# A mixture-of-experts kernel: one weight scaling and the row normalisation go to ScalarE, and GpSimd's step is reordered

**Profiler page.** One profiled execution on the slowest core, in us unless ns is written; L12 is line 12 of the kernel. 1 busy time (PEld: TensorE's weight loads), 2 busy tenths in 40 slices (PEclk: granted clock), 3 DMA queues, 4 the chain that ended last, 5 costly groups with the idle time before them and its releaser, 6 DMA issues. The chain is left out here.

```text
span 1114.5 us, 25515 instructions
## 1 busy us (share of the span) xinstructions
PE 983.5 (88%) x7566; PEld 822.3 (74%) x7567; DVE 822.2 (74%) x1563; ACT 579.3 (52%) x906; POOL 814.8 (73%) x910
## 2 busy tenths in 40 slices
PE   5959988899898888898988992799999999999995
PEld 4847877788787778787877882677777777777763
DVE  6859878888888888888887865457676666757663
ACT  3667676666675766676665740343433333343341
POOL 2218777888797888797878864278888888878763
PEclk9979999999999999999999996899999999999998
DMA  8164748575658485667566627774233232322231
GB/s 246 14 210 156 270 153 264 183 248 174 229 176 269 155 264 168 228 187 252 172 220 205 195 92 254 241 235 119 44 52 51 44 57 39 56 43 49 39 45 19
DMA packets 92201, 170.46 MB, mean 153 GB/s; under 512 B 19952, under 2 KB 69360, under 8 KB 83824
## 3 DMA queue, kind: packets, MB, share of 16 engines
q1 hardware_dynamic: 57296, 133.00, 34.5%
q0 software_dynamic: 24048, 26.23, 14.3%
q10 hardware_dynamic: 10800, 10.52, 3.1%
HBM read 136.91 MB, written 41.19 MB: 160 GB/s over the span
## 5 line engine op out<-in xcount | busy, mean ns | idle before, releaser
L723 PE MATMUL acc<-wh,pt_hi 128*128 128x256 f16 x768 | 211.2, 275 | 2.8 <-DVE pt_lo L1112 2.8
L971 ACT ACTIVATE hf<-tp,b_cols 128x256 f32<-128x256 f32 (+1 forms) x312 | 116.1, 459 | 187.4 <-PE tp L806 183.3
L724 PE MATMUL acc<-wh,pt_hi 128*128 128x256 f16 x768 | 211.2, 275 | 0.0
L725 PE MATMUL acc<-wh,pt_lo 128*128 128x256 f16 x768 | 211.1, 275 | 0.0
L567 POOL DMA_INDIRECT rows_dram<-rows,slot x64 | 161.3, 2520 | 38.6 <-POOL rows L559 26.4
L639 POOL DMA_INDIRECT out<-y_sb,yidx x71 | 118.9, 1674 | 92.2 <-issue 42.8
L820 PE MATMUL acc<-w_sb,h_hi 128*128 x568 | 170.9, 379 | 5.1 <-issue 3.8
L892 ACT ACTIVATE pt_hi<-tp 128x1024 f16<-128x1024 f32 x96 | 96.2, 1022 | 144.8 <-PE tp L707 144.4
L804 PE MATMUL tp<-x_hi,w_sb 128*128 128x256 f16 (+1 forms) x624 | 162.2, 265 | 2.6 <-DVE x_lo L1345 2.5
L806 PE MATMUL tp<-x_down,w_sb 128*128 128x256 f16 (+1 forms) x624 | 162.3, 265 | 0.0
L805 PE MATMUL tp<-x_lo,w_sb 128*128 128x256 f16 (+1 forms) x624 | 161.9, 265 | 0.0
(11 more groups left out here) (170 smaller groups left out, 1953.9 us busy)
## 6 DMA issues: line engine op xcount, KB each, us to landing
adj_sb<-in_adj SPq DMA_DIRECT2D x64, 1024.0 KB
x_late<-in_L_ffn_W SPq DMA_DIRECT2D x32, 512.0 KB
wsplit_dram<-wsp SPq DMA_DIRECT2D x32, 512.0 KB, 2.9
w_sb<-wsplit_dram SPq DMA_DIRECT2D x32, 512.0 KB, 5.6
xs<-rows_dram ACTq DMA_DIRECT2D x32, 260.0 KB, 3.5
wsp<-in_L_ffn_W POOLq DMA_DIRECT2D x32, 256.0 KB
x<-in_x SPq DMA_DIRECT2D x32, 128.0 KB, 2.5
out<-x SPq DMA_DIRECT2D x32, 128.0 KB, 2.3
```

Of the source, the lines that this page charges most:

```text
L723: pe.matmul(o, pt_hi[g][:, cols], wh[:, j, 0, :], start=(j == 0), stop=False)
L724: pe.matmul(o, pt_hi[g][:, cols], wh[:, j, 1, :], start=False, stop=False)
L725: m = pe.matmul(o, pt_lo[g][:, cols], wh[:, j, 0, :], start=False, stop=False)
```

**Old kernel.**

| what | before |
| --- | --- |
| median of 3 runs (lowest, highest) | 1116.82 us (1110.28, 1117.27) |
| the profiled execution: its time, its span | 1116.05 us, 1114.5 us |
| mean granted TensorE clock | 0.957 |
| busy over the span: TensorE, VectorE, ScalarE, GpSimd | 88%, 74%, 52%, 73% |
| busy in 400 to 550 us (attention stage), TensorE, VectorE, ScalarE, GpSimd | 134.36, 127.87, 99.51, 126.28 us of 150 |
| busy in 760 to 1114 us (experts), TensorE, VectorE, ScalarE, GpSimd | 338.42, 223.22, 128.38, 273.18 us of 354 |

**Computes.**

```python
x = x + gnn(_layernorm(x), adj, W, a)                      # gnn: softmax over masked leaky scores, times Wh
x = x + ffn((_layernorm(x))[None], Wr, br, ln_g, ln_b, W1, b1, W2, b2)[0]
...
# gnn
Wh = x @ W
e = leaky_relu((Wh @ a[:d])[:, None] + (Wh @ a[d:])[None, :], 0.2)
alpha = softmax(where(adj > 0 | eye, e, NEG_INF), axis=1)
return alpha @ Wh
...
# ffn, for each row: two experts of the highest logits
logits = xt @ Wr + br
xn = (xt - mu) * rsqrt(var + 1e-5)
h = gelu(einsum('end,edh->enh', xn * ln_g + ln_b, W1) + b1)
y = einsum('enh,ehd->end', h, W2) + b2
out = (weights[:, :, None] * chosen(y)).sum(axis=1)
```

**Change tried.** The low part of a weight chunk is now made by two engines: GpSimd takes the difference (`w_rest`) and ScalarE scales it (`w_scaled`). The chunk buffers grow from two to four, so the store of a chunk stands three steps later in SyncE's list. The normalised row moves from VectorE (subtract, multiply) to ScalarE (scale and shift per partition); GpSimd makes the shift, -mean times rstd, in a new small operation. In GpSimd's step the order becomes gates, scatter, diagonal, row scales, weight difference, casting DMA. On VectorE the one-hots stand ahead of both score passes. On ScalarE the copy of the transposed row stands between the two mask halves.

```diff
-        wsp = [sb(f"wsp{u}", [P, 2 * CW], F16, front) for u in range(2)]
+        wsp = [sb(f"wsp{q}", [P, 2 * CW], F16, front) for q in range(CHUNKS)]
...
+        nb = [sb(f"nb{u}", [P, 1], F32, front) for u in range(2)]
...
-        wf = [row_like(x_late, u * CW, CW) for u in range(2)]
+        wf = [row_like(x_late, q * CW, CW) for q in range(CHUNKS)]
...
-        s_wf = [sem(f"w_chunk_loaded{u}") for u in range(2)]
-        s_wc = [sem(f"w_chunk_hi_loaded{u}") for u in range(2)]
+        s_wf = [sem(f"w_chunk_loaded{q}") for q in range(CHUNKS)]
+        s_wc = [sem(f"w_chunk_hi_loaded{q}") for q in range(CHUNKS)]
-        s_wst = [sem(f"w_chunk_stored{u}") for u in range(2)]
+        s_wst = [sem(f"w_chunk_stored{q}") for q in range(CHUNKS)]
...
             def load_w(e, q):
                 src = w1_view[e, q] if q < 2 else w2_view[e, q - 2]
-                dst = wf[q % 2]
+                dst = wf[q]
                 if q >= 2:
                     dst = dst.rearrange("p (c d) -> p c d", d=D)
-                sp.dma_start(dst, src).then_inc(s_wf[q % 2], 16)
+                sp.dma_start(dst, src).then_inc(s_wf[q], 16)
 
             def store_w(e, q):
                 sp.wait_ge(s_wsp, CHUNKS * e + q + 1)
-                sp.dma_start(wsplit_dram[CHUNKS * e + q], wsp[q % 2][:, :]).then_inc(s_wst[q % 2], 16)
+                sp.dma_start(wsplit_dram[CHUNKS * e + q], wsp[q][:, :]).then_inc(s_wst[q], 16)
 
             load_adj(0, 0)
             load_adj(0, 1)
...
                         if not (last and q == CHUNKS - 1):
                             sp.wait_ge(s_mk[h], i + 1)
                             load_adj(i + 1, h)
-                    if not (first and q < 2):
-                        sp.wait_ge(s_wsp, i - 1)
+                    if not first:
+                        store_w(e - 1, q)
                     load_w(e, q)
-                    if q >= 1:
-                        store_w(e, q - 1)
-                    elif not first:
-                        store_w(e - 1, CHUNKS - 1)
                     load_x1(i, q, first)
 
             sp.wait_ge(s_pc, 8)
...
             tile_step(E - 1, last=True)
-            store_w(E - 1, CHUNKS - 1)
-            for u in range(2):
-                sp.wait_ge(s_wst[u], 16 * E * CHUNKS // 2)
+            for q in range(CHUNKS):
+                store_w(E - 1, q)
...
             for q in range(CHUNKS):
+                sp.wait_ge(s_wst[q], 16 * E)
                 load_chunk(q)
...
             def cast_w(e, q):
 
-                if not (isinstance(e, int) and e == 0 and q < 2):
-                    pool.wait_ge(s_wst[q % 2], 16 * (2 * e + q // 2))
+                if not (isinstance(e, int) and e == 0):
+                    pool.wait_ge(s_wst[q], 16 * e)
                     apart(pool)
                 src = w1_view[e, q] if q < 2 else w2_view[e, q - 2]
-                dst = wsp[q % 2][:, 0:CW]
+                dst = wsp[q][:, 0:CW]
                 if q >= 2:
                     dst = dst.rearrange("p (c d) -> p c d", d=D)
-                pool.dma_start(dst, src).then_inc(s_wc[q % 2], 16)
-
-            def split_w(e, q):
-
-                i = CHUNKS * e + q
-                u = q % 2
-                pool.wait_ge(s_lo, GS * i + 2)
-                pool.wait_ge(s_wf[u], 16 * (2 * e + q // 2 + 1))
-                pool.wait_ge(s_wc[u], 16 * (2 * e + q // 2 + 1))
-                pool.tensor_tensor(wf[u], wf[u], wsp[u][:, 0:CW], ALU.subtract).then_inc(s_wp, 1)
-                pool.wait_ge(s_wp, i + 1)
-                apart(pool)
-                pool.tensor_scalar(wsp[u][:, CW:2 * CW], wf[u], LOSCALE, 0.0, ALU.mult, ALU.add).then_inc(s_wsp, 1)
+                pool.dma_start(dst, src).then_inc(s_wc[q], 16)
+
+            def w_rest(e, q):
+
+                pool.wait_ge(s_wf[q], 16 * e + 16)
+                pool.wait_ge(s_wc[q], 16 * e + 16)
+                pool.tensor_tensor(wf[q], wf[q], wsp[q][:, 0:CW], ALU.subtract).then_inc(s_wp, 1)
 
             def row_scales(n, u):
...
                 apart(pool)
+                pool.tensor_scalar(nb[u][:, :], mv1[:, 0:1], rs[u][:, 0:1], -1.0, ALU.mult, ALU.mult).then_inc(s_nb, 1)
                 pool.tensor_scalar(g2[u][:, :], va[u][:, 0:1], rs[u][:, 0:1], rs[u][:, 1:2], ALU.mult, ALU.mult).then_inc(s_g2, 1)
 
             def gates(n, u, r):
...
                 i = CHUNKS * e + q
                 u = q % 2
-                if within(i, 0, T - 2):
-                    cast_w(e + (q + 1) // CHUNKS, (q + 1) % CHUNKS)
                 if within(i, 3, T + 2):
                     gates(i - 3, 1 - u, (q + 1) % RING)
                     scatter_rows(i - 3, 1 - u, (q + 1) % RING)
-                if within(i, 0, T - 1):
-                    split_w(e, q)
                 if within(i, 0, T - 3):
                     diagonal(i + 2, u)
                 if within(i, 1, T):
                     row_scales(i - 1, 1 - u)
+                if within(i, 0, T - 2):
+                    w_rest(e + (q + 1) // CHUNKS, (q + 1) % CHUNKS)
+                if within(i, 0, T - 3):
+                    cast_w(e + (q + 2) // CHUNKS, (q + 2) % CHUNKS)
 
             cast_w(0, 0)
+            cast_w(0, 1)
             diagonal(0, 0)
             diagonal(1, 1)
+            w_rest(0, 0)
             for q in range(CHUNKS):
                 step(0, q)
             with pool.Fori(1, E - 1) as e:
...
+            for q in range(CHUNKS):
+                pool.wait_ge(s_wst[q], 16 * E)
...
 
+            def normalise(n, u, r, o):
+
+                act.wait_ge(s_nb, n + 1)
+                if within(n, RING, T):
+                    act.wait_ge(s_sc[r], 32 * o)
+                apart(act)
+                act.activation(rows[r][:, 0:D], x1[r][:, :], ACT.Identity, bias=nb[u][:, 0:1],
+                               scale=rs[u][:, 0:1]).then_inc(s_row, 1)
+
             def gate_exp(n, u):
                 act.wait_ge(s_top, n + 1)
                 if within(n, 2, T):
                     act.wait_ge(s_gt, 4 * n - 4)
                 act.activation(exp_gap[u][:, :], gap_l[u][:, :], ACT.Exp).then_inc(s_ge, 1)
 
+            def w_scaled(n, q):
+
+                act.wait_ge(s_wp, n + 1)
+                act.activation(wsp[q][:, CW:2 * CW], wf[q], ACT.Copy, scale=LOSCALE).then_inc(s_wsp, 1)
+
             def router(n):
                 act.wait_ge(s_xlp, n + 1)
                 act.activation(xnt[0][:, :], xt_ps[:, 0:D], ACT.Copy).then_inc(s_xlt, 1)
 
-            def attend(i, r):
+            def attend(i, r, o):
                 u = r % 2
                 now = within(i, 0, T - 1)
                 ahead = within(i, 0, T - 3)
+                back = (r + RING - 1) % RING
+                back_o = o if r > 0 else o - 1
                 if now:
                     p_hi(i, 0)
                     p_hi(i, 1)
                 if ahead:
                     mask(i + 2, u, 0)
-                    mask(i + 2, u, 1)
                 if within(i, 2, T + 1):
                     router(i - 2)
+                if ahead:
+                    mask(i + 2, u, 1)
                 if now:
                     p_hi(i, 2)
                 if within(i, 0, T - 2):
...
                     p_hi(i, 3)
                 if within(i, 0, T - 2):
                     exps(i + 1, 1 - u, 1)
+                if within(i, 1, T):
+                    normalise(i - 1, 1 - u, back, back_o)
                 if within(i, 2, T + 1):
                     gate_exp(i - 2, u)
+                if now:
+                    w_scaled(i, r)
 
             mask(1, 1, 0)
             mask(1, 1, 1)
             exps(0, 0, 0)
             exps(0, 0, 1)
-            steps(act, attend, 2)
+            for i in range(2 * RING):
+                attend(i, i % RING, i // RING)
+            with act.Fori(2, T // RING - 1) as o:
+                for r in range(RING):
+                    attend(RING * o + r, r, o)
+            for i in range(T - RING, T + 2):
+                attend(i, i % RING, i // RING)
 
             act.wait_ge(s_tail_in, 1)
             for k in range(1, E, 2):
...
                 if within(n, 1, T):
-                    dve.wait_ge(s_ve, 2 * n)
+                    dve.wait_ge(s_nb, n)
                 apart(dve)
                 dve.bn_aggr(mv1[:, :], bs1[:, :]).then_inc(s_mv1, 1)
-
-            def normalise1(n, u, r, o):
-
-                dve.wait_ge(s_r1, n + 1)
-                dve.wait_ge(s_mv1, n + 1)
-                if within(n, RING, T):
-                    dve.wait_ge(s_sc[r], 32 * o)
-                apart(dve)
-                dve.tensor_scalar(rows[r][:, 0:D], x1[r][:, :], mv1[:, 0:1], rs[u][:, 0:1], ALU.subtract,
-                                  ALU.mult).then_inc(s_row, 1)
-
 
             def logits(n, u):
                 dve.wait_ge(s_lg, n + 1)
...
                     p_lo(i, 2)
                 if router:
                     keep_top(i - 2, u)
+                    one_hots(i - 2, u)
+                    both_hots(i - 2)
```

(11 more changed lines are left out.)

**Predicted.** With TensorE, VectorE and GpSimd 84 to 90% busy, the order of small waits was taken to decide. 1.6 us off less 0.3 us back, 1.3 us a tile over 31 tiles, is 40 us: 1117 to 1077 us, range 1058 to 1104.

**After the run.** Faster: a run takes 3.2% less time than it did.

| what | before | after |
| --- | --- | --- |
| median (lowest, highest), 4 runs each | 1114.08 us (1110.28, 1117.27) | 1078.78 us (1077.54, 1079.37) |
| ratio, 95% interval | | 0.9679 (0.9657 to 0.9701) |
| span of the profiled execution | 1114.5 us | 1076.0 us |
| busy in 400 to 550 us, TensorE, VectorE, ScalarE, GpSimd | 134.36, 127.87, 99.51, 126.28 us | 136.44, 146.37, 115.86, 133.53 us |

The account below looks back on a forecast made before the run.

Parts of the forecast that it names:

- The sum: Attention stage: 1.6 us off, 0.3 us back, 1.3 us a tile, times 31 tiles is 40 us off 1117 us.
- The expert stage: The part of the kernel outside the attention tiles; its time was forecast to stay as it was.
- the chain through the 1/sqrt: Attention stage: VectorE awaits GpSimd's 1/sqrt to normalise the row, TensorE behind it the one-hots; breaking this saves 1.6 us a tile.
- two waits of 1.6 us a tile: In 16 attention tiles: VectorE waits 25.2 us for GpSimd's 1/sqrt, TensorE 25.6 us for the one-hots behind it.
- the 1.92 us pass: GpSimd's scaling in the weight split: GpSimd loses it; ScalarE gains a weight pass estimated at about 1.0 us.
- 0.41 us taken off VectorE: VectorE loses its row pass of 0.41 us; ScalarE gains a row pass of some 0.45 us a tile.
- strongest way to a slower kernel: ScalarE's row waits for GpSimd's shift, copies behind hold TensorE over 2 us a tile: about 1135 us; slower by over 1%: 0.07.
- VectorE's wait ahead of p_lo: Attention stage: TensorE brings ScalarE's next copy forward by 1.6 us, so some 0.3 us of wait returns in VectorE's p_lo.
- ScalarE's wait of 1 us a tile for the adjacency: Attention stage: should shrink, as SyncE no longer stops for the weight split before issuing the next loads.

**Why the prediction was right in its time and wrong in its cause.**

**The main cause.** GpSimd's list of work set the time of a tile, and the change shortened it by the scaling of the weights' low part. With that one pass put back on GpSimd and all else as after, the kernel took 1112.72 us against 1078.78 us, nothing left of the gain. With only that pass taken off GpSimd, together with the four chunk buffers, it took 1062.93 us (0.9494 of the kernel before), against 1111.16 us (0.9968) with the four buffers alone. Whether the pass gives as much with two buffers was not run.

**The time.** 1077 us were predicted, 1078.78 us were measured, inside the range of 1058 to 1104. The sum was 1.3 us a tile over 31 tiles; the traces show 1.17 us a tile, 36 us. The tile itself was read as 18.75 us, 300 us by 16 tiles; by the starts of the masking operation it was 18.37 us. This did not enter the sum. The expert stage was said to stay, and it did, within 1.2 us.

**The step that failed: the chain through the 1/sqrt.** The prediction took two waits of 1.6 us a tile, VectorE's for GpSimd's scale and TensorE's behind it for the one-hots, as the time that the new order would give back. They were symptoms of a GpSimd that was late everywhere. With the one-hots moved ahead on VectorE and nothing else, TensorE's wait vanished and 0.8% was gained. With four buffers and GpSimd's scales for the row computed ahead of the weight split, but no work moved, the kernel took 1117.26 us, no gain. And in the fastest kernel of all (four buffers, scaling on ScalarE, the orders on GpSimd and VectorE as before) the two waits are still there, 1.2 and 1.1 us a tile. That the forecast 1.3 us a tile came near the measured 1.17 us is luck.

**Where the profile could have shown it.** The prediction named three engines as 84 to 90% busy and looked for the wait. Of 300 us in the middle of the stage GpSimd waited 8.9 us for another engine or a DMA; most of its other idle time was gaps of 0.2 to 0.9 us between its own operations. TensorE and VectorE both waited for others 25 us and more. Here the engine that nobody kept waiting set the pace, at the lowest busy share of the three. The Trainium skill says in "Perfetto Trace Analysis", section "Identifying the Most-Contended Engine", that the most contended engine is the one with the highest occupancy, and that this share serves for GpSimd and VectorE; here VectorE had 85% and GpSimd 84% in 400 to 550 us, so between these two the rule would have named VectorE, and the runs decide for GpSimd.

**The scaling pass.** The prediction did list that GpSimd loses the 1.92 us pass, but gave it no price in the sum. It was the term that carried the gain. Its undisturbed length is 1.04 us and a gap of 0.2 us goes with it, 1.24 us a tile. Put back, it cost 1.12 us a tile by the last starts of the masking operation, which VectorE does once a tile, (640.4 - 605.8) / 31. Taken off with four buffers in place, it gave (639.2 - 590.9) / 31 = 1.56 us. That is 0.3 us more than the pass and its gap; how GpSimd's other operations fall beside VectorE's passes changed with it (the weight difference has a mean of 2.81 us with four buffers alone and 2.15 us here), which was not priced apart.

**The row on ScalarE.** The prediction named 0.41 us taken off VectorE, but did not put it into its sum. With the row put back on VectorE the kernel took 1075.43 us, 3 us less than after, so the move carries none of the gain. The move costs GpSimd a shift operation that takes 1.6 us in the usual tile of the kernel after, and ScalarE waits 2.5 us a tile for it. The prediction's strongest way to a slower kernel was that ScalarE's row waits for GpSimd's shift, and that the copies behind it hold TensorE for over 2 us a tile. ScalarE's wait came, but no wait of TensorE for those copies did: they were ready only 0.2 to 0.3 us late for VectorE. That is the size that the prediction gave for VectorE's wait ahead of p_lo (the low part of the transposed scores), 0.3 us. TensorE waits 1.6 us a tile for p_lo instead, which the prediction did not have.

**The adjacency.** It was said that ScalarE's wait of 1 us a tile for the adjacency would shrink, and it vanished. With four buffers alone this gave 3 us, 0.3%. The buffers matter as a condition: with GpSimd's new order on two buffers the kernel took 1234.6 us, and with the same order on four buffers 1117.26 us. On two buffers GpSimd waited 3.9 us a tile until the chunk before was stored, which is the size of the loss of 3.8 us a tile, and ScalarE waited 4.4 us a tile for the adjacency, whose loads stand behind that store in SyncE's list. Which of the two closes the loop was not run apart.

**What was left.** The kernel after is 16 us slower than four buffers and the moved pass alone. The row on ScalarE is 3 us of it (1078.78 to 1075.43 us). The other 12.5 us (1075.43 to 1062.93 us) lie in the two new orders, the weight difference made a step earlier and the earlier copy on ScalarE, which were not told apart. GpSimd's new order alone, with no work moved, cost 6 us on four buffers (1111.16 to 1117.26 us), while the one-hots moved ahead alone gave 7.6 us. The kernel after is also held by a second full list: VectorE is busy 292.7 of 300 us in it, against 255.5 before and 276.0 in the fastest kernel. The traces offer a reason that was only argued: with the score passes back to back, GpSimd's 1/sqrt and shift start under them and last 2.85 and 1.59 us instead of 0.72 and 0.26 us, and VectorE's cast of 128x2 runs into GpSimd's weight difference and lasts 2.05 instead of 0.17 us. In the faster kernel the 1/sqrt takes 0.72 us and the cast 0.17 us.

**What to carry to other kernels.**

Before pricing a wait, ask of each engine how long it waited for others. Here the one that hardly did set the pace, though its busy share was the lowest of three, and the waits for it on other engines were its shadow. Price first what the change takes off that engine's list or adds to it. An order that looks good for one engine can stop it and others through a buffer that must be stored first and through a shared list of DMA issues, so free both (here by more buffers) before moving the producer back. And where two engines stop each other, a new order changes their lengths as well as their waits.

**What was not expected of the hardware.**

- Small GpSimd operations took several times their length beside VectorE's passes over two SBUF operands: 0.72 us became 2.85 us, 0.26 us became 1.59 us, and the issue of a scatter 0.97 us became 4.95 us. Their mean in a profile is thus no price; the shortest length and the overlap are. The pass that the change moved shows a mean of 1.92 us in 300 to 600 us of the kernel before, and a median of 1.04 us.
- The stop came in both directions: VectorE's cast of 128x2 elements took 2.05 us beside GpSimd's 2.13 us difference.
- TensorE's granted clock fell to 0.50 of full speed, its lower level of 1.2 GHz, in 432 to 434 us of the kernel before, after it had waited for the one-hots at 427 to 430 us. In the kernel after it stayed at 1.00 from 100 to 640 us. With the wait filled by matmuls whose results are unused, the clock stayed at 1.00 in 250 to 550 us, and the kernel took 0.3% longer. Here the falls of the clock cost nothing that full clock gave back, since TensorE did not set the pace.
